# First dense graph layer: the bias of each row and the scaling of its features made on GpSimd

## What was changed

GpSimd, idle in this stage, gets the small instructions that make bias and limit from the row maximum (five there, since the last one is split in two) and the scaling of the 128x64 features. The guard of the sum and its reciprocal stay on VectorE and now signal `weighed`; GpSimd waits for it, scales, and signals `p_ready` to TensorE. SyncE's load of the next rows waits for `weighed`.

```diff
             def turn4(b, r, quarter, half):
                 store_mask(b, r)
-                sp.wait_ge(p_ready, b - 1)
+                sp.wait_ge(weighed, b - 1)
                 load4(b + 2, r + 2)
...
             barrier(pool, 1)
+            summing = Steps(pool, pool_steps)
+
+            def l0_bias(b):
+                sc, m = proj[:, b, 0:1], mx[b % 4]
+                pool.wait_ge(row_maxed, b + 1)
+                summing.do(pool.tensor_scalar(m[:, 1:2], m[:, 0:1], lowest[:, :], sc, ALU.max, ALU.add))
+                summing.do(pool.tensor_scalar(m[:, 2:3], m[:, 1:2], 0.2, m[:, 1:2], ALU.mult, ALU.max))
+                summing.do(pool.tensor_scalar(m[:, 1:2], m[:, 2:3], -1.0, sc, ALU.mult, ALU.add))
+                summing.do(pool.tensor_scalar(m[:, 0:1], sc, 0.2, None, ALU.mult))
+                pool.tensor_tensor(m[:, 0:1], m[:, 0:1], m[:, 2:3], ALU.subtract).then_inc(bias_ready, 1)
+
+            def l0_weight(b):
+                m = mx[b % 4]
+                pool.wait_ge(weighed, b + 1)
+                pool.tensor_scalar(lw[b % 2][:, 0:D], feat[:, b, :], m[:, 2:3], None, ALU.mult).then_inc(p_ready, 1)
+
+            l0_bias(0)
+            l0_bias(1)
+            for b in range(NB):
+                if b + 2 < NB:
+                    l0_bias(b + 2)
+                l0_weight(b)
...
             def l0_top(b, r, between=None):
                 # mask wait, row maximum into m[:, 0:1] as before
                 if between:
                     between()
                 dve.wait_ge(row_maxed, b + 1)
-                do(V.tensor_scalar(m[:, 1:2], m[:, 0:1], lowest[:, :], sc, ALU.max, ALU.add))
-                do(V.scalar_tensor_tensor(m[:, 2:3], m[:, 1:2], 0.2, m[:, 1:2], ALU.mult, ALU.max))
-                ran(V.tensor_scalar(m[:, 1:2], m[:, 2:3], -1.0, sc, ALU.mult, ALU.add))
-                V.scalar_tensor_tensor(m[:, 0:1], sc, 0.2, m[:, 2:3], ALU.mult, ALU.subtract).then_inc(bias_ready, 1)
...
             def l0_back(b, r):
-                ran(V.scalar_tensor_tensor(ptile[par], ptile[par], 1.0, ctile4[r], ALU.min, ALU.mult, accum_out=m[:, 3:4]))
-                settle()
+                do(V.scalar_tensor_tensor(ptile[par], ptile[par], 1.0, ctile4[r], ALU.min, ALU.mult, accum_out=m[:, 3:4]))
                 do(V.tensor_scalar(m[:, 2:3], m[:, 3:4], 0.0, m[:, 3:4], ALU.is_equal, ALU.add))
-                do(V.reciprocal(out=m[:, 2:3], in_=m[:, 2:3]))
-                V.tensor_scalar(lw[par][:, 0:D], feat[:, b, :], m[:, 2:3], None, ALU.mult).then_inc(p_ready, 1)
+                V.reciprocal(out=m[:, 2:3], in_=m[:, 2:3]).then_inc(weighed, 1)
```

More of the change, by code:

```diff
@@ L366, in build @@
         half_ps = sem("half_ps")
-        msgr_sb, pool_steps = sem("msgr_sb"), sem("pool_steps")
+        msgr_sb, pool_steps, weighed = sem("msgr_sb"), sem("pool_steps"), sem("weighed")
         run_out = [sem(f"run_out{i}") for i in range(2)]
@@ L747, in _ @@
             z.then_inc(setup_p, 1)
-            summing = Steps(pool, pool_steps)
             summing.do(pool.memset(run[1], 0.0))
@@ L1622, in l0_top @@
             def l0_top(b, r, between=None):
-                sc = proj[:, b, 0:1]
                 dve.wait_ge(masked, b + 1)
-                if not isinstance(b, int):
-                    fence(dve, dve_go)
                 m = mx[r]
```

## What the kernel has to compute

```python
hW = h @ W.T
s1 = hW @ a1
s2 = hW @ a2
e = leaky_relu(s1[src] + s2[dst], 0.2)
m = segment_max(e, src, num_segments=N)
ex = exp(e - m[src])
denom = segment_sum(ex, src, num_segments=N)
att = ex / denom[src]
msg = att[:, None] * hW[src]
h_prime = zeros_like(hW).at[dst].add(msg)
x = hW + h_prime              # then a layer norm, and the residual
```

## Where the time went without the edit

| | |
|---|---|
| median of 3 runs | 4374.7 us (4370.52 to 4386.09) |
| the profiled execution's own time | 4378.04 us, span 4376.0 us |
| busy over the span | DVE 3768.1, PE 3345.8, ACT 2147.6, POOL 1860.1 us |
| layer 0 in the middle, 867 to 1136 us (269 us) | DVE 260.4, ACT 188.4, PE 176.7, POOL 0.0 us busy; granted TensorE clock 0.80, DMA share 0.58 |
| period of one block there | 11.48 us |

### Its profile

One profiled execution on the slowest core, in us unless ns is written; L12 is line 12 of the kernel. 1 busy time (PEld: TensorE's weight loads), 2 busy tenths in 40 slices (PEclk: granted clock), 3 DMA queues, 4 the chain that ended last, 5 costly groups with the idle time before them and its releaser, 6 DMA issues. The chain is left out here.

```text
span 4376.0 us, 65796 instructions
## 1 busy us (share of the span) xinstructions
PE 3345.8 (76%) x20105; PEld 1485.7 (34%) x20105; DVE 3768.1 (86%) x6296; ACT 2147.6 (49%) x4398; POOL 1860.1 (43%) x3682
## 2 busy tenths in 40 slices
PE   5666564366399999999991999999999996167166
PEld 2112111211144444444440444444444443122122
DVE  8999997599788888888888888888888886898898
ACT  6999985377334434343341444344344342076076
POOL 0100345200377777776760566666666666000000
PEclk9889987588699999999995999999999998589589
DMA  4763899866255555555550233333333332545545
GB/s 167 304 251 151 279 318 321 273 204 216 75 139 142 143 151 142 139 142 146 141 138 12 85 94 91 93 94 91 94 92 91 94 92 69 206 168 205 183 164 181
DMA packets 373210, 675.88 MB, mean 154 GB/s; under 512 B 74685, under 2 KB 274941, under 8 KB 361217
## 3 DMA queue, kind: packets, MB, share of 16 engines
q1 hardware_dynamic: 308752, 569.80, 39.7%
q0 software_dynamic: 39568, 78.78, 7.1%
q10 hardware_dynamic: 24544, 23.10, 1.8%
HBM read 399.80 MB, written 271.65 MB: 153 GB/s over the span
## 5 line engine op out<-in xcount | busy, mean ns | idle before, releaser
L735 POOL DMA_INDIRECT arena<-h_table,srci x808 | 779.3, 965 | 311.9 <-issue 205.2
L830 PE MATMUL banks<-arena 128*128 128x500 bf16 x1440 | 420.7, 425 | 264.9 <-DVE arena L1482 203.5
L1779 DVE TENSOR_TENSOR arena<-banks,arena 128x1024 f32<-128x1024 f32 x404 | 493.6, 1222 | 63.1 <-PE banks L934 57.3
L1892 DVE TENSOR_TENSOR arena<-banks,arena 128x512 f32<-128x512 f32 x808 | 518.9, 684 | 32.2 <-PE banks L1037 8.7
L1900 DVE TENSOR_TENSOR arena<-banks,arena 128x512 f32<-128x512 f32 x808 | 517.1, 682 | 0.4 <-PE banks L1043 0.4
L1167 ACT ACTIVATE arena<-arena,h 128x128 bf16<-128x128 f16 x1440 | 454.2, 386 | 61.6 <-DVEq L1398 40.7
L1326 ACT ACTIVATE arena<-banks 64x256 f32<-64x256 f32 x808 | 305.2, 378 | 336.9 <-PE banks L1069 329.9
L1057 PE MATMUL banks<-arena 128*64 128x256 f32 x3232 | 438.1, 392 | 0.5 <-DVE arena L1902 0.5
L1043 PE MATMUL banks<-arena 64*128 64x512 f32 x1616 | 435.4, 617 | 1.4 <-DVE arena L1900 0.9
L940 PE MATMUL banks<-arena 128*64 128x256 f32 x3232 | 429.0, 387 | 0.0
L1470 DVE TENSOR_SCALAR arena<-arena,agg 128x500 bf16<-128x500 f16 x1440 | 412.0, 358 | 0.2 <-DVE h L1462 0.2
(11 more groups left out here) (302 smaller groups left out, 6387.0 us busy)
## 6 DMA issues: line engine op xcount, KB each, us to landing
arena<-c_flat SPq DMA_DIRECT2D x75, 1562.5 KB, 6.8
slots<-arena SPq DMA_DIRECT2D x90, 1000.0 KB, 4.2
arena<-hs_dump SPq DMA_DIRECT2D x404, 128.0 KB
arena<-mask_rows SPq DMA_DIRECT2D x50, 781.2 KB, 4.3
arena<-in_edge_attr SPq DMA_DIRECT2D x202, 128.0 KB
arena<-placed SPq DMA_DIRECT2D x202, 128.0 KB
xs_dump<-arena SPq DMA_DIRECT2D x202, 128.0 KB
hs_dump<-arena SPq DMA_DIRECT2D x202, 128.0 KB
```

The lines of the kernel that those rows point to most:

```text
L735: pool.indirect_dma_start(out=xs[par][:, k * D:(k + 1) * D], out_offset=None, in_=h_table, in_offset=bass.IndirectOffsetOnAxis(ap=srci[:, ...
L830: last = pe.matmul(ps[4 + r % 2][:, 0:BW], row_hot[r][:, k * P:(k + 1) * P], col_hot[r][:, k * BW:(k + 1) * BW], start=k == 0, stop=k == K ...
L1779: V.tensor_tensor(bt_pair[i].rearrange("p (j n) -> p j n", j=2), banks[:, 5 * COLS:7 * COLS].rearrange("p (j n) -> p j n", j=2), h2k[t % 2 ...
L1892: V.tensor_tensor(dt_[j % 2], ps[3 + j % 2][:, :], xat[t % 3], ALU.mult).then_inc(dt_sb, 1)
```

## Timing with the edit

New time over old: 1.0068, so slower.

The changed kernel takes 4405.38 us (4399.88 to 4409.07, 9 runs), the kernel before 4374.18 us (4370.52 to 4386.09, 10 runs) on the same chips: 31.2 us more, a ratio of 1.0068, 95% interval 1.0058 to 1.0078. The profiled execution took 4407.73 us, its span is 4405.9 us.

A forecast was written before the change was run, and what follows sets the result against it. VectorE was taken to bound the stage: 22 us saved over 23 turns, cut to 18 us by load and mask, less 1 to 2 us of GpSimd latency, about 17 us less: 4358 us, range 4349 to 4371.

The forecast's parts named there:

- VectorE bounds the stage, and loses 0.95 us of its 11.48 us per block with the change: VectorE, back to back in each block: 0.70 us of bias instructions and 0.25 us behind the reciprocal go, leaving about 10.53 us.
- Load and mask then become nearly as long as VectorE's part: Load of C and its mask, 10.6 to 10.7 us, about equal VectorE's 10.53; blocks of about 10.7 us, 18 us over 23 turns.
- GpSimd's part takes some 2 us and is hidden: Mid-stage: five GpSimd instructions take some 2 us with waits, against about 7 us between a maximum and the score needing it.
- The price of 0.29 us for a GpSimd instruction on 128x64: Time of one GpSimd instruction on 128x64, read from profile rows and used for GpSimd's small instructions in this stage.
- The first and the last blocks see 1 to 2 us of latency: Only the first blocks and the last two see GpSimd's latency, 1 to 2 us in all.
- The strongest way to a loss: GpSimd's six small instructions keep VectorE from operands: 1.75 us back for 0.95 saved, 0.8 us more per block, about 4394 us.
- A chance of 0.05 for a loss: Whole kernel: the chance given to its becoming slower by over 0.5%.

## Afterwards

### Why the prediction was wrong

The prediction said 4358 us (4349 to 4371), a gain of 0.4%; the kernel took 4405.4 us, a loss of 0.7%.

**The main cause.** In this stage each of VectorE's three long instructions (maximum, middle, back; 3.4 us each, 10.3 of 11.5 us of a block) has two input tensors in SBUF, and while such an instruction runs, GpSimd's small instructions, which all read SBUF, don't get through: of the 150 that the change puts there, none starts and ends while one of those runs. The first bias instruction, of 0.37 us by itself, took up to 6.8 us, the score waited for the bias 60.3 us in all and VectorE for the score 48.5 us, in 13 of 25 blocks. With one of the two inputs read from PSUM (125 columns repeated 25 times, not the right ones), and the change otherwise whole, 134 of the 150 start and end while a long VectorE instruction runs, the longest bias instruction took 0.38 us and the longest scaling 0.46, and the kernel 4349.4 us, 15.4 us faster than the kernel before on that chip (4364.75 us); with the same access made to SBUF again it took 4395.4 us, 30.6 us slower. Those 46 us are the price of the collision, and they turn a gain of 15 us into a loss of 31. The Trainium skill, page "SBUF — State Buffer", section "Who interferes with whom", says: "A DVE instruction with two SBUF inputs contends with a GpSimd instruction that reads SBUF"; the pair of runs agrees with it, 4395.4 us against 4349.4.

**Step by step:**

- *VectorE bounds the stage, and loses 0.95 us of its 11.48 us per block with the change.* Right. With the collision taken away (one input in PSUM), two maxima with no wait between them lie 10.49 us apart (988.93 to 999.42 us), against 10.53 forecast.
- *Load and mask then become nearly as long as VectorE's part, and give back some 0.17 us a block.* Right in kind and about right in size: in that run the maximum waited for the mask 4.9 us in all over 21 blocks, 0.23 us each, and the blocks took 10.78 us on average, against 10.7 forecast.
- *GpSimd's part takes some 2 us and is hidden, with 7 us between a maximum and the score that needs its bias.* This is the step that failed. The five bias instructions took 1.7 us only without the collision; with it, the bias came 11 us after the maximum in every second block, and the score waited for it. The price of 0.29 us for a GpSimd instruction on 128x64 was taken from a stage (2420 to 3685 us) in which VectorE's neighbouring instructions read one input from PSUM (`banks`) and take 0.68 us, not 3.4, where the dense stage has `arena<-arena`. The number was right and its conditions weren't carried along. The forecast had no term at all for GpSimd being kept waiting. The page of the kernel before has one of those neighbours:

```profile
L1892 DVE TENSOR_TENSOR arena<-banks,arena 128x512 f32<-128x512 f32 x808 | 518.9, 684 | 32.2 <-PE banks L1037 8.7
```

- *The first and the last blocks see 1 to 2 us of latency.* Too small, and again by the collision. At the end of the stage the scaling of the second to last block lasted 3.56 us, until the last back had ended, so TensorE had both last blocks still to do, 13.53 us, when VectorE was done, against 7.17 us before. From the start of the last reciprocal to the `MEMSET` behind TensorE's products it takes 13.7 us in place of 7.8. Not all of that is the second row: TensorE had stood still for 8.0 us, and the clock granted to it was 0.56 for the next 6.5 us and 1.00 behind them. With one input in PSUM, where a row took 5.5 us at a granted clock of 1.00, that last stretch took 6.3 us, and the stage behind its last maximum 26.4 us in place of 31.2. By that row two rows would take an estimated 11 us, so some 2.5 of the 13.53 us are the clock. With the scaling alone on GpSimd the late end gave back 3.6 of the 6.3 us gained before it, and the kernel took 4365.4 us against 4364.0, a difference within the noise.
- *The strongest way to a loss: GpSimd keeps VectorE from its operands for as long as it works, 0.8 us a block, 4394 us.* A collision, but told the wrong way round, and that its 4394 us lie nearer to the outcome than the forecast is luck. VectorE's middle took 3.52 us in place of 3.47 where GpSimd had got in ahead of it, 0.05 us each time. What costs is that GpSimd waits for VectorE, and that the score, and then VectorE itself, wait for GpSimd. The price worked out from instruction lengths on GpSimd couldn't see that. A chance of 0.05 for a loss was too low for a move onto an engine of which the rows showed nothing in this stage.

**How the loss adds up.** Twelve of the 13 waits for the score lie between the first maximum and the last, 48.5 - 4.0 = 44.5 us; what VectorE no longer does saves an estimated 0.95 us in each of 23 turns, 22 us; that leaves 22.5 us, and 22.1 us are measured (289.6 us in place of 267.5). Behind the last maximum come 4.7 us more. The end behind VectorE's last reciprocal is 5.9 us longer, by the two rows that TensorE still had to do and its lower clock in the first of them; VectorE's own part there was 1.3 us shorter (22.2 in place of 23.5), in spite of the thirteenth wait of 4.0 us, as before it had waited 4.1 us there for the last exponential. That is 26.8 of the 29.9 us by which the two profiled executions differ (31.2 us between the medians); the rest lies outside this stage and wasn't looked into.

**Which half does it.** With bias and limit alone on GpSimd the kernel was 26.5 us slower, with the same 13 waits. With the scaling alone there no difference could be measured (ratio 1.0005, 0.9995 to 1.0014).

### What to carry to other kernels

Before small work goes from VectorE to GpSimd, read what VectorE runs meanwhile: if its instructions are long and read two tensors from SBUF, a GpSimd instruction of 0.3 us can last as long as they do, and a dependent chain of five can wait several times over. Such a move is harmless only for results that nobody needs within that time, and even then the one tried here, the scaling, gained nothing that could be measured. With one of VectorE's inputs in PSUM it gained 15.4 us in place of 30.6 lost, but with columns that are not the right ones: the true row has 3125 columns, TensorE holds seven banks of PSUM in this stage, and whether both fit was not tried. A price read in another stage should be carried over only together with what its neighbours did there: how long their instructions are and in which memories their operands lie.

### What the runs showed that was not expected

- GpSimd gets in at some borders between long VectorE instructions and not at others. Behind a maximum, where VectorE reads out its accumulator (0.08 us), a waiting instruction got in and the middle behind it took 3.52 us in place of 3.47. Between the middle and the back, which has no such readout ahead of it, it never did: all those that arrived in the middle lasted until the back's end, 6.6 to 6.8 us (twelve in the changed kernel, and twelve again, of 6.8 us each, with bias and limit alone on GpSimd). That the readout is what opens the door is only inferred from these borders.
- The stage falls into a rhythm of two: in the block in which VectorE stands still for some 4 us, GpSimd catches up with everything, and the next block has no wait (13 waits in 25 blocks, in all three kernels with the bias on GpSimd and both of VectorE's inputs in SBUF).
- An input in PSUM in place of SBUF left VectorE's long instructions at 3.40 to 3.47 us, and made no measurable difference to the kernel before (ratio 0.9999, 0.9990 to 1.0009).
